# A selective-scan and attention kernel: one scan drive in four on GpSimd, and another layout of PSUM banks in attention

## The diff under test

In the scan, states go in pairs. For the even state VectorE makes both drives, as before. For the odd state it makes the first; the second is made by GpSimd in SBUF (`pool_drive`), from a row of B that a DMA broadcasts from DRAM (`b_rows`). ScalarE writes that tile's decay into the PSUM banks which VectorE's fourth drive took before, and copies zeros to the batch starts there first. In attention, row logits get four banks (2, 3, 6, 7), so that each of a turn's two row maxima has a pair of its own; turned stack and turned queries share bank 0; values and turned values share bank 1. The turn of the queries moves behind the second half of the logits, the two shift instructions move into the next turn, interleaved with the two of the division, and ScalarE's second exponential moves ahead of its copy of the queries. Declarations of semaphores and the waits of `turn_attn` are left out of the diff.

```diff
@@ -39,6 +39,7 @@
 SLOTS = 4
 SPLIT = 3 * HD
 RANK = 64
+ROW_BANKS = (2, 3, 6, 7)
 OUT_BANKS = (0, 2, 3, 1)
 LOW_BANKS, TURN_BANKS = (7, 0, 2, 1), (3, 6)
 TWO_PI_HI = 6.28125
@@ -195,7 +196,8 @@
         low_hiT, low_loT = turnedT[:, 0:2], turnedT[:, 2:4]
         scaled_rows = nc.dram_tensor("scaled_rows", (TOK, DM), F32, kind="Internal").ap()
         routed_rows = nc.dram_tensor("routed_rows", (TOK + NS * P, DM), F32, kind="Internal").ap()
-        c_saved_rows = nc.dram_tensor("c_saved_rows", (DS, TOK), F32, kind="Internal").ap()
+        bc_saved_rows = nc.dram_tensor("bc_saved_rows", (2 * DS, TOK), F32, kind="Internal").ap()
+        pool_drive, b_rows = drive[:, 0, :], drive[:, 1, :]
 
 
         x_loaded = sem("x_loaded")
...
@@ -353,14 +356,17 @@
             sp.dma_start(br_row[:], h["br"].to_broadcast([P, NE])).then_inc(last_w_loaded, 16)
 
             sp.wait_ge(xdbl_copied, 2)
-            sp.dma_start(c_saved_rows, xdbl[DS:2 * DS, :]).then_inc(c_saved, 16)
-            sp.wait_ge(c_saved, 16)
-            sp.wait_ge(setup_done, 1)
+            sp.dma_start(bc_saved_rows, xdbl[0:2 * DS, :]).then_inc(bc_saved, 16)
+            sp.wait_ge(bc_saved, 16)
+            sp.wait_ge(bc3_done, 1)
             for n in range(DS):
+                if n % 2 == 0:
+                    wait_from_one(sp, pool_drive_done, n // 2)
+                    sp.dma_start(b_rows, bc_saved_rows[n + 1:n + 2, :].to_broadcast([P, TOK])).then_inc(b_loaded, 16)
                 if n >= 2:
                     for et in range(KT):
                         sp.wait_ge(read_done[et], n - 1)
-                sp.dma_start(c_rows[:, n % 2, :], c_saved_rows[n:n + 1, :].to_broadcast([P, TOK])) \
+                sp.dma_start(c_rows[:, n % 2, :], bc_saved_rows[DS + n:DS + n + 1, :].to_broadcast([P, TOK])) \
                   .then_inc(c_loaded[n % 2], 16)
 
             for b in range(NB):
@@ -634,6 +640,7 @@
 
                 pe.wait_ge(built, i + 1)
                 wait_from_one(pe, turnedT_ready, i)
+                wait_from_one(pe, queryT_ready, i - 2)
                 for n in range(4):
                     ins = nc.tensor.transpose(ps[:, 0, n * P:(n + 1) * P],
                                               stack[:, k, n].rearrange("p g r -> p (g r)"), ident)
@@ -644,8 +651,10 @@
                 if j == 0 and g % 2 == 0:
                     if g == 0:
                         pe.wait_ge(turnedT_ready, i + 1)
-                    wait_from_one(pe, max_done, 2 * i + g // 2)
-                ins = mm(ps[:, 2 + g % 2, j * L:(j + 1) * L], rowsT[rows_of(g, SPLIT), k, j * P:(j + 1) * P],
+                    wait_from_one(pe, max_done, 2 * i + g // 2 - 1)
+                    if isinstance(i, int) and i == 0 and g == 2:
+                        pe.wait_ge(q_rotated, NB)
+                ins = mm(ps[:, ROW_BANKS[g], j * L:(j + 1) * L], rowsT[rows_of(g, SPLIT), k, j * P:(j + 1) * P],
                          keysT[rows_of(g, SPLIT), k, :], start=True, stop=True, tile_position=(g * ROWS, 0),
                          skip_group_check=True)
                 if j == 1 and g % 2 == 1:
@@ -654,9 +663,9 @@
             def turn_queries(i, k):
 
                 pe.wait_ge(shift_done, i + 1)
-                wait_from_one(pe, queryT_ready, i)
+                pe.wait_ge(turnedT_ready, min(i + 3, NG) if isinstance(i, int) else i + 3)
                 for n in range(2):
-                    ins = nc.tensor.transpose(ps[:, 1, n * P:(n + 1) * P],
+                    ins = nc.tensor.transpose(ps[:, 0, n * P:(n + 1) * P],
                                               stack[:, k, n].rearrange("p g r -> p (g r)"), ident)
                 ins.then_inc(query_turned, 1)
 
@@ -677,18 +686,18 @@
                 pe.wait_ge(exp_done, 2 * i + 2)
                 pe.wait_ge(v_copied, i + 1)
                 wait_from_one(pe, o_copied, i)
+                wait_from_one(pe, attn_done, i)
                 for g in range(G):
                     for j in range(2):
-                        ins = mm(ps[rows_of(g, ROWS), 6, 0:L], v_ones[:, k % 2, j, g, :],
+                        ins = mm(ps[rows_of(g, ROWS), 1, 0:L], v_ones[:, k % 2, j, g, :],
                                  prob[k % 2][:, g, j * L:(j + 1) * L], start=(j == 0), stop=(j == 1),
                                  tile_position=(0, g * ROWS))
                 ins.then_inc(pv_done, 1)
 
             def turn_values(i, k):
                 pe.wait_ge(o_copied, i + 1)
-                wait_from_one(pe, attn_done, i)
                 for n in range(2):
-                    ins = nc.tensor.transpose(ps[:, 7, n * P:(n + 1) * P], o_sb[:, k % 2, n * P:(n + 1) * P], ident)
+                    ins = nc.tensor.transpose(ps[:, 1, L + n * P:L + (n + 1) * P], o_sb[:, k % 2, n * P:(n + 1) * P], ident)
                 ins.then_inc(o_turned, 1)
 
             def attention_turn(i, k, live):
@@ -702,8 +711,6 @@
                         logit_cols(i - 3, (k + 1) % SLOTS, 3, j)
                 if live(1):
                     turn_stack(i + 1, (k + 1) % SLOTS)
-                if live(-1):
-                    turn_queries(i - 1, (k + 3) % SLOTS)
                 if live(-4):
                     turn_values(i - 4, k)
                 for j in range(2):
@@ -713,6 +720,8 @@
                     if live(-2):
                         logit_cols(i - 2, (k + 2) % SLOTS, 0, j)
                         logit_cols(i - 2, (k + 2) % SLOTS, 1, j)
+                if live(-1):
+                    turn_queries(i - 1, (k + 3) % SLOTS)
                 if live(-3):
                     values(i - 3, (k + 1) % SLOTS)
 
...
@@ -856,19 +865,26 @@
                 nc.scalar.activation(read[:, et, :], read[:, et, :], ACT.Ln, bias=one_col[:]).then_inc(log_done, 1)
 
 
-            def decays(n):
+            def decays(n, pair, odd):
                 for et in range(KT):
                     act.wait_ge(delta_done, et + 1)
-                    wait_from_one(act, scan_done[et], n)
-                    nc.scalar.activation(
-                        decay[:, et, :].rearrange("p (b l) -> p b l", b=NB)[:, :, 1:],
-                        delta[:, et, :].rearrange("p (b l) -> p b l", b=NB)[:, :, 1:],
-                        ACT.Exp, scale=neg_a[:, et, bass.ds(n, 1)]).then_inc(decay_ready[et], 1)
+                    if odd and et == 1:
+
+                        act.wait_ge(drive_done, 3 * pair + 3)
+                        into = turn_ps[1].rearrange("p (b l) -> p b l", b=NB)
+                        nc.scalar.copy(into[:, :, 0], zeros8[:, 0:NB])
+                    else:
+                        wait_from_one(act, scan_done[et], n)
+                        into = decay[:, et, :].rearrange("p (b l) -> p b l", b=NB)
+                    nc.scalar.activation(into[:, :, 1:], delta[:, et, :].rearrange("p (b l) -> p b l", b=NB)[:, :, 1:],
+                                         ACT.Exp, scale=neg_a[:, et, bass.ds(n, 1)]).then_inc(decay_ready[et], 1)
 
             act.wait_ge(setup_done, 1)
-            decays(0)
-            with nc.scalar.Fori(1, DS) as n:
-                decays(n)
+            for n in range(2):
+                decays(n, 0, n == 1)
+            with nc.scalar.Fori(1, DS // 2) as pair:
+                for n in range(2):
+                    decays(2 * pair + n, pair, n == 1)
 
             def norm_rstd(r, b):
                 act.wait_ge(ln_stats, NB * r + b + 1)
@@ -941,7 +957,7 @@
             def copy_queryT(i, k):
                 act.wait_ge(query_turned, i + 1)
                 wait_from_one(act, cols_done, 2 * (i - 1))
-                nc.scalar.copy(queryT[k % 2][:], ps[:, 1, 0:L]).then_inc(queryT_ready, 1)
+                nc.scalar.copy(queryT[k % 2][:], ps[:, 0, 0:L]).then_inc(queryT_ready, 1)
 
             def exponentials(i, k, pair):
                 act.wait_ge(cols_done, 2 * i + pair + 1)
@@ -953,17 +969,17 @@
             def copy_o(i, k):
                 act.wait_ge(pv_done, i + 1)
                 wait_from_one(act, o_turned, i - 1)
-                nc.scalar.copy(o_sb[:, k % 2, :], ps[:, 6, 0:L]).then_inc(o_copied, 1)
+                nc.scalar.copy(o_sb[:, k % 2, :], ps[:, 1, 0:L]).then_inc(o_copied, 1)
 
             def attention_turn(i, k, live):
                 if live(-3):
                     exponentials(i - 3, (k + 1) % SLOTS, 1)
                 if live(1):
                     copy_turnedT(i + 1, (k + 1) % SLOTS)
+                if live(-2):
+                    exponentials(i - 2, (k + 2) % SLOTS, 0)
                 if live(-1):
                     copy_queryT(i - 1, (k + 3) % SLOTS)
-                if live(-2):
-                    exponentials(i - 2, (k + 2) % SLOTS, 0)
                 if live(-3):
                     copy_o(i - 3, (k + 1) % SLOTS)
 
@@ -1079,27 +1095,41 @@
                 ins = vec.tensor_tensor(du[:, et, :], delta[:, et, :], u[:, et, :], ALU.mult)
             own.then_wait(ins)
 
-            def scan_state(n, k):
-
```

(87 more changed lines are left out.)

## The computation

```python
def step(state, xs):                      # L0_xattn: scan along the 256 positions of each batch
    d_t, B_t, C_t, u_t = xs               # DI = 256 channels, DS = 16 states
    dA = jnp.exp(d_t[..., None] * A)
    state = state * dA + (d_t * u_t)[..., None] * B_t[:, None, :]
    y_t = jnp.einsum('ben,bn->be', state, C_t)
    return (state, y_t)
...
q = apply_axial_rope(q, pos_map)          # L1_xattn: 32 heads of 8 channels
k = apply_axial_rope(k, ctx_pos_map)
logits = jnp.einsum('bqhd,bkhd->bhqk', q, k) * scale
w = jax.nn.softmax(logits, axis=-1)
attn = jnp.einsum('bhqk,bkhd->bqhd', w, v)
```

## Baseline

| | before |
|---|---|
| median of 3 runs | 453.09 us (452.44 to 453.6) |
| profiled execution: time / span | 452.66 us / 450.8 us |
| mean granted clock of TensorE, share of full speed | 0.913 |
| busy share of the span: PE, DVE, ACT, POOL | 78%, 72%, 45%, 43% |
| chain that ended last: DVE, PE, issue | 40%, 39%, 13% |

### Its profile

The page is one execution under the profiler, slowest core; times in us unless marked ns, Lnnn a source line. Parts: engine busy times, 40 slices in busy tenths (PEclk is TensorE's granted clock), DMA queues, the critical chain, the costliest instruction groups (busy, mean ns, idle before and its releaser), DMA issues.

```text
span 450.8 us, 6861 instructions
## 1 busy us (share of the span) xinstructions
PE 350.3 (78%) x2092; PEld 199.6 (44%) x2092; DVE 324.1 (72%) x525; ACT 200.9 (45%) x323; POOL 195.2 (43%) x330
## 2 busy tenths in 40 slices
PE   5073367767678799879999495878888888789997
PEld 1021122323223353336666374545555555456477
DVE  1949999999999883434333887788888888708445
ACT  1764423324333063112222222678888888864112
POOL 0100757667566302578874055455455545130000
PEclk9787598888996999899999885699999999999999
DMA  7992121221212001342111500000000000000002
GB/s 228 369 314 93 47 92 48 93 72 68 93 47 93 0 2 36 116 95 70 37 47 51 184 0 0 1 3 2 0 0 0 0 0 1 1 1 1 0 25 70
DMA packets 17514, 27.05 MB, mean 60 GB/s; under 512 B 3741, under 2 KB 11653, under 8 KB 17493
## 3 DMA queue, kind: packets, MB, share of 16 engines
q1 hardware_dynamic: 16053, 22.86, 15.2%
q0 software_dynamic: 1440, 3.93, 3.2%
HBM read 22.66 MB, written 4.13 MB: 59 GB/s over the span
## 4 chain that ended last, share of the span: by engine, by line
DVE 40%; PE 39%; issue 13%; ACT 3%; DMA 2%; DVEq 1%; POOL 1%; SPq 1%
DVE row_max L1275 16%; DVE state L1095 9%; PE ps L566 6%; PE ps L648 6%; DVE ps L1090 5%; PE ps L520 3%; PE ps L771 3%; PE ps L795 3%; PE ps L584 3%; DMA consts<-in_consts 2%; DVE stats L1014 2%; PE ps L485 2%; PE ps L608 2%; PE ps L504 2%; PE ps L669 1%
## 5 line engine op out<-in xcount | busy, mean ns | idle before, releaser
L1275 DVE TENSOR_REDUCE row_max<-ps 128x4 f32<-128x1024 f32 x64 | 78.4, 1225 | 11.4 <-PE ps L648 8.4
L1095 DVE TENSOR_TENSOR_SCAN state<-decay,ps 128x1024 f32<-128x1024 f32 x32 | 71.3, 2268 | 0.0
L863 ACT ACTIVATE decay<-delta,neg_a 128x1020 f32<-128x1020 f32 x32 | 36.7, 1146 | 73.0 <-DVE state L1095 71.4
L1387 POOL TENSOR_TENSOR read<-state,c_rows 128x1024 f32<-128x1024 f32 x16 | 37.4, 2354 | 47.5 <-DVE state L1095 47.5
L648 PE MATMUL ps<-turnedT 24*128 24x256 f32 x256 | 34.1, 345 | 21.0 <-DVE row_max L1275 20.3
L1387 POOL TENSOR_TENSOR rot<-state,c_rows 128x1024 f32<-128x1024 f32 x15 | 35.0, 2356 | 17.3 <-DVE state L1095 17.3
L427 PE MATMUL ps<-bc,ident 96*128 96x512 bf16 x32 | 12.3, 476 | 38.7 <-DVE state L1095 38.7
L1090 DVE TENSOR_TENSOR ps<-du,ps 128x1024 f32<-128x1024 f32 x32 | 39.3, 1229 | 2.2
L438 PE MATMUL ps<-read,consts 128*128 128x512 f32 x64 | 40.0, 784 | 0.0
L648 PEld LDWEIGHTS ps<-turnedT 24*128 24x128 f32 x256 | 20.6, 196 | 43.4 <-DVE row_max L1275 31.4
L950 ACT ACTIVATE drive<-ps 128x1024 f32<-128x1024 f32 x32 | 32.8, 1024 | 9.6 <-PE ps L669 8.9
(11 more groups left out here) (212 smaller groups left out, 744.3 us busy)
## 6 DMA issues: line engine op xcount, KB each, us to landing
c_rows<-c_saved_rows SPq DMA_DIRECT2D x16, 512.0 KB, 3.7
gu_w<-in_gu_w SPq DMA_DIRECT2D x9, 512.0 KB, 8.2
down_w<-in_down_w SPq DMA_DIRECT2D x9, 256.0 KB, 8.5
x_tok<-in_x SPq DMA_DIRECT2D x1, 1024.0 KB, 8.3
scaled_rows<-decay SPq DMA_DIRECT2D x4, 256.0 KB, 2.2
read<-routed_rows SPq DMA_DIRECT2D x4, 256.0 KB, 3.6
out<-x_tok SPq DMA_DIRECT2D x8, 128.0 KB, 1.7
ctxT<-in_ctxT SPq DMA_DIRECT2D x1, 512.0 KB, 3.8
```

What stands on the lines that cost most here:

```text
L863: nc.scalar.activation(decay[:, et, :].rearrange("p (b l) -> p b l", b=NB)[:, :, 1:], delta[:, et, :].rearrange("p (b l) -> p b l", b=NB)[ ...
L1095: vec.tensor_tensor_scan(state[:, et, :], decay[:, et, :], drive_ps[et], 0.0, ALU.mult, ALU.add).then_inc(scan_done[et], 1)
L1275: vec.tensor_reduce(row_max[:, k % 2, :, 2 * pair:2 * pair + 2].rearrange("p j g -> p g j"), ps[:, 2:4, :].rearrange("p g (j n) -> p g j n ...
L1387: pl.tensor_tensor(products[k][:, et, :], state[:, et, :], c_rows[:, k, :], ALU.mult) \
```

## Measured

The kernel now needs 3.6% less time.

The changed kernel takes 437.06 us (436.26 to 437.99), the kernel before 452.88 us (452.44 to 453.6): a ratio of 0.9642, 95% interval 0.9607 to 0.9677. The profiled execution of the changed kernel has a span of 434.4 us against 450.8 us. So 16 us went, where the prediction had 12. TensorE is busy for 82% of the span (78% before), VectorE for 70% (72%), GpSimd for 49% (43%).

A forecast was written before the change was run, and what follows sets the result against it. VectorE was taken to pace the scan, and row maxima alternating with TensorE's refill to pace attention. 453.1 - 9.0 (scan) - 3.0 (attention) = 441.1 us; predicted 441.0 us, range 436.5 to 446.0 us.

The forecast's parts named there:

- The scan term: Scan stage: one VectorE drive fewer per pair saves 9.8 us, dependency gaps return 0.8 us; gain about 9.0 us.
- GpSimd would just keep up with a fifth multiplication in each pair: Scan stage: GpSimd's five multiplications per pair take 11.8 us, against about 12.8 us left to VectorE.
- The attention term: Attention: four row-logit banks remove TensorE's wait, turn from 3.66 to 3.55 us; about 3 us over some 28 full turns.
- What would have made it slower: Attention: shared banks make it serial, 0.45 us in each of 32 turns, 14.4 us lost, about 458 us; slower given 0.04.

## Looking back

### Why the prediction was right in kind and short in size

**The main cause.** The kernel went from 452.88 to 437.06 us for two separate reasons. VectorE sets the pace of the scan and has one 1.23 us multiplication less in each of eight pairs of states: the stage took 115.33 us and takes 106.38. With only this part the kernel took 444.2 us, and its scan 106.36 us. And TensorE may refill one pair of row-logit banks while VectorE still takes the maximum of the other: attention took 133.3 us and takes 127.5. With only the wait of two banks put back, the kernel took 444.6 us, and its attention 133.95 us, so without that slack nothing of attention's gain is left.

**The scan term, 9.0 us forecast, 8.95 measured.** It was 8 x 1.23 us less one dependency gap of about 0.1 us per pair. The pair went from 13.92 to 12.80 us. Right.

**GpSimd would just keep up with a fifth multiplication in each pair.** Right, at 5 x 2.35 = 11.75 us in 12.80 us, and VectorE never waited for it. What the prediction did not see is that this holds only because the fourth scan reads its decay from PSUM. With only this decay put back in SBUF, GpSimd's read beside that scan took 4.33 us instead of 2.35 and the pair 13.77 us. The end of the stage grew longer too, and the whole 9 us of the scan's gain was gone: the stage took 116.8 us and the kernel 447.6 us (one timing).

**The attention term, 3 us forecast, 5.8 measured.** This is the step that was mis-sized. The prediction took 0.1 us a turn over 28 full turns, from a turn of 3.66 us in the middle of the stage. In the middle that was right: full turns follow each other every 3.60 us on average after the change, and every 3.70 before. From group 8's first maximum to the last of all that makes 2.5 us (87.0 before, 84.5 after). But from the last maximum to the first projection the changed kernel takes 2.2 us longer (12.0 before, 14.2 after), so that 0.3 us is left. With the attention part alone and with the two-bank wait put back, which both have the new order, the granted clock there was 1.00 and this end took 12.7 us; in the changed kernel the clock from 366 us on was 0.92. So about 0.7 of the 2.2 us goes with the new order, in which the shifts come one turn later, and about 1.5 with the clock (an estimate from these traces).

The gain lies in the first eight groups, 34.3 us before and 28.8 after, which the prediction left out. The old banks made refill and maximum alternate from the first group on, and both engines waited for each other. With four banks the first four maxima began within 3.7 us instead of 6.2. Some 2 us after the first one the granted clock fell to 0.50, so TensorE's refill was long and the old alternation slow (half a turn 2.21 us against 1.83 at full clock). Put back alone, the wait cost 4.5 us in these eight groups, 2.6 of them in the first four maxima. No run had this start at full clock. But three half turns at 1.83 us make 5.5 us, so most of what the first four maxima gain does not need the low clock (an estimate).

**A part of the start may be another thing.** In the kernel before, three of the four 1.26 us additions of the output bias on GpSimd met a shift instruction of VectorE, which has two SBUF inputs, and that took 1.14 to 1.20 us instead of 0.17. The maxima behind these shifts began 0.35, 0.70 and 0.80 us later than by the pace of the half turns beside them, 1.85 us in all (an estimate). In the changed kernel and with the attention part alone no shift met such an addition. With the wait put back one did, for 0.66 us, and its first eight groups took 33.3 us against 34.3. The new order also has a price at the start: one maximum waits 2.1 to 2.2 us for TensorE, where the longest such wait before was 0.98. So how much of the start's gain belongs to the meetings stays open; none was tried by itself.

**The rest of the 16 us.** The feed-forward took 1.2 us less, in which TensorE's granted clock gave 1.7 us (the same sixteen matmuls took 8.85 us at a clock of 0.81 before and 7.15 at 1.00 after). The first drive came 0.5 us earlier, but in the six traces it came anywhere from 40.6 to 43.7 us, so this says nothing of the change. The clock's part does not follow the change of the scan ahead of it: with the scan part alone the matmuls took 8.83 us, with the attention part alone 7.13 us. Why the faster ones are just those of the kernels with the new attention, which runs later, stays open.

**What would have made it slower** was said to be that the shared banks make attention serial, 0.45 us a turn. The transposes of the queries and the values do wait behind the shift and the division, but in the turn at 316.80 us that chain ends within 0.1 us of the exponentials' chain (318.92 and 318.97 us), and the turn is 3.6 us, no longer than before.

### What to carry to other kernels

When work is moved from VectorE to GpSimd, count what both will read from SBUF at the same time: here the move paid 9 us with one operand of the VectorE instruction in PSUM, and nothing with both in SBUF (one timing). When a double buffer makes a producer and a consumer alternate, look for the stretch where they have nothing else to wait for or where one of them is slow (here a pipeline's start and a low granted clock). Alternating, they take the sum of both times, and an average over full turns hides what that costs at the start. A gain in a kernel whose granted clock varies from run to run has to be booked by stage: 1.7 us of this one lay in matmuls that the change does not touch.

### What the runs showed of the hardware

Where two instructions with two SBUF inputs each overlapped on VectorE and GpSimd, the later one gained nearly all that the earlier one had still to run, and showed it as its own duration: GpSimd's read 4.33 us instead of 2.35, VectorE's shift 1.18 us instead of 0.17. One such meeting in the kernel before (timeline):

```profile
277.90 1.26 POOL L1483 TENSOR_TENSOR x_tok<-x_tok,out_b 128x512 f32<-128x512 f32 x1
...
278.02 1.18 DVE L1287 SCALAR_TENSOR_TENSOR gu_w<-row_max,gu_w 128x8 fp32r<-128x8 f32 x1
...
282.69 0.17 DVE L1287 SCALAR_TENSOR_TENSOR gu_w<-row_max,gu_w 128x8 fp32r<-128x8 f32 x1
```

The shift at 278.02 started 0.12 us after the addition and ended with it; the next, at 282.69, met nothing. Two SBUF inputs were not needed in one case. With the wait of two banks put back, the first shift instruction, which reads only `row_max`, took 0.66 us instead of 0.17 and also ended with the addition:

```profile
271.46 1.26 POOL L1537 TENSOR_TENSOR x_tok<-x_tok,out_b 128x512 f32<-128x512 f32 x1
272.10 0.66 DVE L1316 TENSOR_SCALAR gu_w<-row_max 128x8 fp32r<-128x8 f32 x1
```

A row maximum, which reads PSUM, or a scan with one operand in PSUM kept its length beside any of them (1.23 and 2.27 us).
